# x1 split by parity and plane ahead of a convolution: a new layout, order and engine

**Profiler page.** One profiled execution on the slowest core, in us unless ns is written; L12 is line 12 of the kernel. 1 busy time (PEld: TensorE's weight loads), 2 busy tenths in 40 slices (PEclk: granted clock), 3 DMA queues, 4 the chain that ended last, 5 costly groups with the idle time before them and its releaser, 6 DMA issues.

```text
span 1159.3 us, 14382 instructions
## 1 busy us (share of the span) xinstructions
PE 894.5 (77%) x5467; PEld 492.8 (43%) x5467; DVE 823.6 (71%) x972; ACT 562.3 (49%) x474; POOL 83.5 (7%) x79
## 2 busy tenths in 40 slices
PE   7896868669999999997999999300000199999998
PEld 6775757544444444443444444100000144444443
DVE  6376668678977787779877788988889545555552
ACT  1124323335233333338688777499889233333440
POOL 2236371200000000000000000000000000000000
PEclk9988888889999999999999999755555599999999
DMA  9477555700442242247687887559993213333331
GB/s 345 175 247 218 164 169 157 227 1 19 159 168 92 105 164 95 86 171 290 243 321 276 325 322 288 230 183 391 426 425 139 92 59 118 118 120 124 124 121 53
DMA packets 64682, 218.79 MB, mean 189 GB/s; under 512 B 4801, under 2 KB 20545, under 8 KB 50561
## 3 DMA queue, kind: packets, MB, share of 16 engines
q1 hardware_dynamic: 64640, 218.26, 51.9%
HBM read 119.54 MB, written 98.70 MB: 188 GB/s over the span
## 4 chain that ended last, share of the span: by engine, by line
PE 60%; issue 16%; DVE 8%; ACT 3%; DMA 2%; POOL 1%; SPq 0%; DVEq 0%; ACTq 0%; POOLq 0%
PE bank L1565 30%; PE bank L1626 20%; PE bank L1490 3%; PE bank L1578 3%; PE bank L1582 1%; PE bank L1463 1%; DVE sb_st_lo L964 1%; DVE sb_st_hi L963 1%; POOL sb_arena L1386 1%; ACT sb_arena L1158 1%; ACT sb_arena L1259 1%; DMA x_rows<-sb_arena 1%; DMA sb_wd_region<-in_L_ffn_w_gate 1%; DVE sb_arena L1000 1%; DMA sb_arena<-x_halves 1%
## 5 line engine op out<-in xcount | busy, mean ns | idle before, releaser
L1565 PE MATMUL bank<-sb_arena 128*128 128x512 f16 x1920 | 420.0, 380 | 4.6 <-ACT sb_arena L1234 4.2
L1565 PEld LDWEIGHTS bank<-sb_arena 128*128 (+1 forms) x1920 | 187.2, 98 | 227.8 <-ACT sb_arena L1234 5.2
L1626 PE MATMUL bank<-sb_wd_region,sb_arena 128*128 128x512 f16 x1056 | 229.8, 381 | 0.0
L1626 PEld LDWEIGHTS bank<-sb_wd_region,sb_arena 128*128 128x128 f16 x1056 | 103.8, 98 | 125.7 <-issue 2.2
L1614 PE MATMUL bank<-sb_dgS,sb_ones 128*128 128x128 f32 x8 | 3.2, 498 | 186.4 <-DVEq L1094 186.4
L1217 ACT ACTIVATE sb_arena<-bank,sb_gS 128x512 f32<-128x512 f32 x88 | 60.5, 687 | 151.2 <-PE bank L1565 130.0
L963 DVE TENSOR_REDUCE sb_st_hi<-sb_arena 128x1 f32<-128x2048 f32 x44 | 100.2, 2278 | 2.2 <-ACT sb_arena L1217 2.2
L964 DVE TENSOR_REDUCE sb_st_lo<-sb_arena 128x1 f32<-128x2048 f32 x44 | 100.1, 2276 | 0.0
L1490 PE MATMUL bank<-sb_wd_region,sb_arena 128*128 128x128 f16 x1536 | 98.2, 228 | 0.0
L1490 PEld LDWEIGHTS bank<-sb_wd_region,sb_arena 128*128 128x128 f16 x1536 | 95.8, 103 | 4.5 <-issue 1.3
L1353 ACT ACTIVATE sb_arena<-sb_arena 128x2816 f16<-128x2816 f32 x16 | 40.8, 2550 | 88.6 <-DVE sb_arena L1072 88.6
(11 more groups left out here) (170 smaller groups left out, 1098.4 us busy)
## 6 DMA issues: line engine op xcount, KB each, us to landing
gate_raw<-sb_arena SPq DMA_DIRECT2D x11, 2048.0 KB, 6.3
sb_arena<-gate_raw SPq DMA_DIRECT2D x22, 1024.0 KB, 7.8
gated_raw<-sb_arena SPq DMA_DIRECT2D x20, 1024.0 KB, 4.1
sb_arena<-gated_raw SPq DMA_DIRECT2D x20, 1024.0 KB, 8.8
up_raw<-sb_arena SPq DMA_DIRECT2D x9, 2048.0 KB, 9.2
sb_arena<-up_raw SPq DMA_DIRECT2D x18, 1024.0 KB, 10.5
product_raw<-sb_arena SPq DMA_DIRECT2D x10, 1024.0 KB, 8.7
sb_arena<-product_raw SPq DMA_DIRECT2D x16, 640.0 KB, 6.0
```

The lines of the kernel that those rows point to most:

```text
L1565: last = T.matmul(dst, lhs, rhs_of(xh * KT + k), start=(n == 0), stop=(n == 3 * KT - 1))
L1626: last = T.matmul(bank[s * DT + t][:, :], hd[:, s, o_:o_ + P], wdT[:, m, wh], start=(n == 0), stop=(n == 3 * MT - 1))
```

**Timings so far.**

| what | value |
|---|---|
| time, median of 3 | 1170.0 us (1163.76 to 1174.62) |
| the profiled execution's own time | 1161.1 us |
| span of the profiled execution | 1159.3 us |
| PE busy | 894.5 us (77%) |
| DVE busy | 823.6 us (71%) |
| ACT busy | 562.3 us (49%) |
| POOL busy | 83.5 us (7%) |
| mean granted TensorE clock | 0.89 of full speed |
| first convolution matmul | 76.4 us |
| first gate projection | 254.0 us |

**Computes.**

```python
# x (128, 32, 512) f32: 4096 rows of 512; cond_128 (128, 128)
# L0_cond: a mixture of 8 1x1 convolutions, weights att by an MLP on cond
h = gelu(gelu(emb @ W0 + b0) @ W1 + b1)
att = softmax(h @ W2 + b2)
agg_w = einsum('bk,koi->boi', att, weight)
out = einsum('boi,bih->boh', agg_w, x) + (att @ bias_k)[:, :, None]
# L0_ffn: 4 experts of rank 16, two of them by rank of the logits
logits = out @ Wr.T
gates = softmax(keep the top 2 of logits)
delta = sum_e gates_e * ((out @ A_e.T) @ B_e.T) * SCALE
x1 = x + delta
# L1_cond: a grouped convolution of 9 taps along the 512 positions, plus ctx(cond)
y = conv1d(x1, w, pad=4, groups=4) + ctx[:, :, None] + bias
# L1_ffn: gate and up projections to 1376, down again to 512; every tensor is
# quantised by its range over the whole tensor, the weights in blocks of 32
result = x1 + qffn(y)
```

**Change tried.** On the host, the positions of x, of the columns of B and of the rows of the down weight are put in the order (parity, plane, index), and the result is put back in order. So x1 comes out of the delta matmul in the order in which the halves are stored, and the high and low halves are made from contiguous reads. The low halves move from GpSimd to VectorE. The gated middle has two buffers, and the gates of a group are made one step earlier; TensorE turns the gated middle ahead of the first tile of a step and runs delta behind it. Of z0, steps 5 to 7 move into the convolutions; the first gate rows are loaded and quantised later, and so is ctx. The reduction in the first mixture becomes three adds.

```diff
+def by_plane(v):
+    return np.ascontiguousarray(v.reshape(v.shape[:-1] + (H // 4, 2, 2)).swapaxes(-1, -3)).reshape(v.shape)
...
-        gmid = at(o, [GT, ER], F32)
+        gmid = [at(o + i * GT * ER * 4, [GT, ER], F32) for i in range(2)]
...
+        MIX_IN = {1: 2, 3: 3}
+        Z0_AFTER = {0: (1, 5), 1: (3, 6), 2: (3, 7)}
...  SyncE
             sp.dma_start(cst[:, :], a["consts"]).then_inc(s_cst, 16)
-            load_gate_rows(0)
...
-            load_gate_rows(1)
+            for m in range(2):
+                load_gate_rows(m)
...  VectorE
                 .then_inc(s_ev, 1)
-            prep_gate(0)
             dve.wait_ge(s_pe, PE_AT["logits"])
...
-            ch.then(V.tensor_reduce(mixacc[:, 0], mix_terms.rearrange("p k n -> p n k"), AX.X, ALU.add))
+            for n in (4, 2):
+                ch.then(V.tensor_tensor(mix_terms[:, 0:n], mix_terms[:, 0:n], mix_terms[:, n:2 * n], ALU.add))
+            ch.then(V.tensor_tensor(mixacc[:, 0], mix_terms[:, 0], mix_terms[:, 1], ALU.add))
...
+            def x1_low(s):
+                dve.wait_ge(s_hi0, s * PARITY + PARITY)
+                if s:
+                    dve.wait_ge(s_hw[(s - 1) % 2], (s - 1) // 2 * 32 + 32)
+                for a_ in range(PARITY):
+                    src = xres[s % 2][:, :, a_ * H // 2:(a_ + 1) * H // 2].rearrange("p t (q n) -> p t q n", q=2)
+                    inner = [h[:, a_].rearrange("p (t q) n -> p t q n", t=SUP)[:, :, :, 1:PLANE - 1] for h in (hiS, loS)]
+                    V.tensor_tensor(inner[1], src, inner[0], ALU.subtract).then_inc(s_lo0, 1)
...
             for s in range(2):
                 add_delta(s)
+                x1_low(s)
...  ctx, moved behind x1_low(1)
+            prep_gate(0)
+            z_out(1)
+            gates(1)
             prep_gate(1)
...
             for s in range(STEPS):
-                if s % 2 == 0 and s // 2 + 1 < GROUPS:
-                    z_out(s // 2 + 1)
-                    gates(s // 2 + 1)
+                if s + 2 < STEPS:
+                    add_delta(s + 2)
                 if s:
                     y_range(s - 1)
                 if s + 2 < STEPS:
-                    add_delta(s + 2)
-                units_ = PREPS.get(s, ())
-                for m in units_:
+                    x1_low(s + 2)
+                if s in MIX_IN:
+                    z_out(MIX_IN[s])
+                    gates(MIX_IN[s])
+                for m in PREPS.get(s, ()):
                     prep_gate(m)
...  ScalarE
-                src = xres[s % 2].rearrange("p t (n q r) -> p r t q n", q=2, r=PARITY)
                 for a_ in range(PARITY):
+                    src = xres[s % 2][:, :, a_ * H // 2:(a_ + 1) * H // 2].rearrange("p t (q n) -> p t q n", q=2)
                     inner = hiS[:, a_].rearrange("p (t q) n -> p t q n", t=SUP)[:, :, :, 1:PLANE - 1]
-                    A.activation(inner, src[:, a_], ACT.Copy).then_inc(s_hi0, 1)
+                    A.activation(inner, src, ACT.Copy).then_inc(s_hi0, 1)
...  GpSimd
-            for s in range(STEPS):
-                if s in (0, 3, 5):
-                    mix(s // 2 + 1)
-                x1_low(s)
+            for g in range(1, GROUPS):
+                mix(g)
...  TensorE
             pe.wait_ge(s_mixp, 16)
-            z0(0, 0)
-            z0(0, 1)
             pe.wait_ge(s_ev, EV_AT["attexp"])
...
-            z0(0, 2)
-            z0(0, 3)
+            for s in range(2):
+                for t in range(SUP):
+                    z0(s, t)
...
+            mixed(0)
+            for t in range(SUP):
+                z0(2, t)
...  ctx
-            for s in (1, 2):
-                for t in range(SUP):
-                    z0(s, t)
-            mixed(0)
+            pe.wait_ge(s_ev, EV_AT["bT"])
+            pe.wait_ge(s_act, ACT_AT["sumaw"])
+            turn_gated(0)
+            turn_gated(1)
+            delta(0)
+            delta(1)
             for t in range(SUP):
                 z0(3, t)
-            pe.wait_ge(s_ev, EV_AT["bT"])
-            pe.wait_ge(s_act, ACT_AT["sumaw"])
-            pe.wait_ge(s_ev, EV_AT["ctx_hi"])
-            turn_gated(0)
-            delta(0)
+            mixed(1)
             for t in range(SUP):
                 z0(4, t)
-            turn_gated(1)
-            delta(1)
-            for s in (5, 6, 7):
-                for t in range(SUP):
-                    z0(s, t)
 
             for s in range(STEPS):
-                if s % 2 == 0 and s // 2 + 1 < GROUPS:
-                    mixed(s // 2 + 1)
+                if s + 2 < STEPS:
+                    turn_gated(s + 2)
                 for t in range(SUP):
                     convolve(s, t)
-                    if s + 2 < STEPS:
-                        if t == 1:
-                            turn_gated(s + 2)
-                        if t == 2:
-                            delta(s + 2)
+                    if t == 0 and s + 2 < STEPS:
+                        delta(s + 2)
+                    if t == 1 and s in MIX_IN:
+                        mixed(MIX_IN[s])
+                    if Z0_AFTER.get(s, (None,))[0] == t:
+                        for i in range(SUP):
+                            z0(Z0_AFTER[s][1], i)
                     m = TURNS[s].get(t)
                     if m is not None:
                         turn_gate(m)
```

More of the change, by code:

```diff
@@ L82, with by_position @@
 M_END = M_B + H
+def by_plane(v):
+    return np.ascontiguousarray(v.reshape(v.shape[:-1] + (H // 4, 2, 2)).swapaxes(-1, -3)).reshape(v.shape)
+def by_position(v):
+    return np.ascontiguousarray(v.reshape(v.shape[:-1] + (2, 2, H // 4)).swapaxes(-1, -3)).reshape(v.shape)
 def packed(v):
@@ L102, in packed @@
     mix[:, M_SIDE:M_B] = v["fside_S_0"][None, :]
-    mix[:, M_B:M_END] = np.tile(v["L0_ffn_B"].transpose(0, 2, 1).reshape(ER, H), (2, 1))
+    mix[:, M_B:M_END] = np.tile(by_plane(v["L0_ffn_B"].transpose(0, 2, 1).reshape(ER, H)), (2, 1))
     w = v["L1_cond_weight"]
@@ L115, in packed @@
     return {"consts": constants(), "cond_pack": cond, "mix_pack": mix, "taps": taps.reshape(P, KK * CHAN),
-            "x_turned": np.ascontiguousarray(v["x"].reshape(TOK, H).T)}
+            "x_turned": np.ascontiguousarray(v["x"].reshape(TOK, H).T), "x": by_plane(v["x"]),
+            "L1_ffn_w_down": np.ascontiguousarray(by_plane(v["L1_ffn_w_down"].T).T)}
 PE_SETUP = ["h1", "h2", "logits", "attrep", "attT", "aggb", "sumaw", "ctx"]
@@ L215, in build @@
         o += GT * AWN * 4
-        gmid = at(o, [GT, ER], F32)
-        o += GT * ER * 4
+        gmid = [at(o + i * GT * ER * 4, [GT, ER], F32) for i in range(2)]
+        o += 2 * GT * ER * 4
         mixbd = at(o, [GT, P], F32)
@@ L538, in _ @@
                 sp.wait_ge(s_hw[i], pair * 32 + 32)
+                if s == 1:
+                    sp.wait_ge(s_ev, EV_AT["ctx_lo"])
                 if s >= 2:
@@ L858, in gates @@
                 ch.then(V.tensor_tensor(ex, ex, by_e(inv), ALU.mult))
-                if g:
-                    dve.wait_ge(s_gt, g * 2)
-                V.tensor_tensor(gmid.rearrange("p t (e r) -> p t e r", e=EXP_N),
+                if g >= 2:
+                    dve.wait_ge(s_gt, g * 2 - 2)
+                V.tensor_tensor(gmid[g % 2].rearrange("p t (e r) -> p t e r", e=EXP_N),
                                 zbuf[:, :, 0:ER].rearrange("p t (e r) -> p t e r", e=EXP_N),
@@ L878, in y_range @@
                 ch(V.tensor_reduce(st_lo[:, col:col + 1], v, AX.X, ALU.min))
+            dve.wait_ge(s_act, ACT_AT["sumaw"])
             z_out(0)
@@ L883, in _ @@
                 add_delta(s)
+                x1_low(s)
+            dve.wait_ge(s_pe, PE_AT["ctx"])
+            ch.then(V.tensor_tensor(ctxf[0:STEPS].rearrange("p (i o) -> p i o", o=CHAN),
+                                    bank[5][0:STEPS, :].rearrange("p (i o) -> p i o", o=CHAN),
+                                    side[0:STEPS].unsqueeze(1).broadcast_to([STEPS, H // CHAN, CHAN]), ALU.add))
+            V.tensor_copy(ctxrow[0:STEPS], ctxf[0:STEPS]).then_inc(s_ev, 1)
+            dve.wait_ge(s_ev, EV_AT["ctx_hi"])
+            V.tensor_tensor(ctxrow[CHAN:CHAN + STEPS], ctxf[0:STEPS], ctxrow[0:STEPS], ALU.subtract).then_inc(s_ev, 1)
+            prep_gate(0)
+            z_out(1)
+            gates(1)
             prep_gate(1)
@@ L1138, in z0_out @@
                 A.activation(z0s[:, s * SUP:(s + 1) * SUP].rearrange("p t n -> p (t n)"),
-                             bank[s % 2][:, 0:SUP * AWN], ACT.Copy).then_inc(s_z0e, 1)
+                             bank[s % 2 if s < 5 else 5][:, 0:SUP * AWN], ACT.Copy).then_inc(s_z0e, 1)
             def gates_exp(g):
@@ L1167, in _ @@
             z0_out(0)
+            z0_out(1)
             act.wait_ge(s_pe, PE_AT["aggb"])
@@ L1171, in _ @@
             A.activation(sumaw, bank[4][:, 0:AWN], ACT.Copy).then_inc(s_act, 1)
-            z0_out(1)
             z0_out(2)
             gates_exp(0)
+            gmid_out(0)
+            gmid_out(1)
+            x1_high(0)
             z0_out(3)
-            gmid_out(0)
```

(69 more changed lines are left out.)

**Effect.** Change in run time: -3.1%.

| | before | after |
|---|---|---|
| median time | 1166.88 us (1161.13 to 1174.62) | 1131.89 us (1127.91 to 1132.7) |
| ratio after to before | | 0.9689, 95% interval 0.9623 to 0.9755 |
| span of the profiled execution | 1159.3 us | 1130.3 us |
| first convolution matmul | 76.4 us | 76.4 us |
| last convolution ends, about | 245.3 us | 213.7 us |

The kernel became 35.0 us faster by the medians. The executions of the kernel before lie mostly near 1161 or near 1170 us, and the profiled one took 1161.1 us, so the two traces show 29.0 of the 35.0 us. The stretch from the first to the last convolution became 31.6 us shorter (168.9 to 137.3); what follows the first projection took 905.3 us before and 907.8 us after.

The account below looks back on a forecast made before the run. It took the bound to be a chain round the engines that leaves PE waiting 42.7 us among the convolutions; about 35 us goes, the earlier start adds nothing, sum about -35: 1136 us, 1119 to 1158 in 8 of 10 cases.

Parts of the forecast that it names:

- The bound: Convolution stretch, 169.60 us: neither PE nor DVE fills it; about 35 of PE's 42.7 us of waiting goes, off the end.
- The two waits that it named: PE's waits between convolutions: 11.49 us for a mixture GpSimd finished late, 6.89 us for a gather of the halves.
- The earlier start: Setup: first convolution some 10 us earlier as z0 matmuls leave, but they return between convolutions; worth nothing by itself.
- The first half: Setup: the first convolution begins some 10 us earlier, because the z0 matmuls of steps 5 to 7 leave it.
- The second half: Between the convolutions: the z0 matmuls of steps 5 to 7, 11.60 us, come back as PE work.
- The making of the halves: Each step: two POOL passes for low halves, 5.3 us, become two DVE passes of about 2.3 us together.
- VectorE's 14 us: Convolution stretch: six of the eight low halves, about 14 us, are added to DVE's 117.86 us, against the gain.
- The other side: Convolution loop: DVE becomes the chain, steps wait for it as for GpSimd, 14 us added: about 1182 us; slower 0.04.
- main term: Convolution stretch: most of PE's 42.7 us of waiting goes, about 35 us, and comes off the end.

**Why the prediction was right, and where it was not.**

The main cause: TensorE's waits between the first and the last convolution fell from 42.0 to 7.9 us, and two parts of the change did it, the new order and the new layout. The order alone, with the old layout and GpSimd, took 1144.7 us; the layout alone, in the kernel before, took 1144.7 us; both together, with the low halves still on GpSimd, took 1123.4 us (before: 1169.3 us). That is about 25 us each by the medians, and 14.6 and 17.0 us by the profiled executions, which is what the traces can account for. The move of the low halves to VectorE is no cause of the gain: it cost 8.5 us by the medians (6.8 us by the start of the first projection in the traces), and the changed kernel stands at 1131.9 us. Which piece of the new order gives how much was not taken apart.

- **The bound.** The prediction said that neither engine fills the stretch of the convolutions, that PE waits there for 42.7 us, and that about 35 us of this would go. It was 34 us (42.0 to 7.9), and it did come off the end, since the projections cannot begin before the range of y is known. The two waits that it named went to nothing: 11.49 us for a mixture, 6.89 us for a gather. But these are 18.4 of the 42.0 us. Another 17.7 us were waits for weight rows that VectorE was still quantising, and such waits the prediction counted as a new cost; they fell to 5.0 us. That 35 and 34 agree so well is in part luck. So is the agreement of the totals: the two traces differ by 29.0 us, 31.6 us from the convolutions less 2.5 us behind them, and what the other 6 us of the 35.0 between the medians are, no trace shows.
- **The earlier start.** The prediction said that the first convolution would begin some 10 us earlier, and that the z0 matmuls of 11.6 us would come back between the convolutions. The first half failed: it began at 76.4 us as before, after a wait of 12.78 us for the gates of the second group. These now have to be there before the loop begins, and VectorE came to them late, behind two steps' low halves, the context row and the first weight rows. With the gates placed ahead of those rows alone, the start came at 69.9 us and the time was 1126.5 us. The second half held (11.2 us), but the sum hardly felt it: the granted clock in the stretch rose from 0.88 to 0.97. A group of 48 matmuls takes 2.84 us at a granted clock of 1.00 and took 4.33 us behind the wait of 12.78 us, where the clock was 0.61; before, five groups behind waits of 4.8 to 11.5 us took 3.9 to 4.8 us. So PE's work rose by 2.5 us and not by 11. Two terms were missed, the lost start (10 us) and the clock (8.7 us), and they nearly cancelled.
- **The making of the halves.** The prediction named two ACT passes of 2.05 us and let only the low halves shrink, 5.3 to 2.3 us, by going to VectorE. Two passes there took 2.6 us, nearly as said. But the engine was not the gain. Contiguous reads shorten the passes wherever they run (ACT 2.05 to 1.05 us, GpSimd 2.66 to 2.10, VectorE 2.06 to 1.32), and the halved ACT passes had no term in the sum. Put back alone, the old layout cost 20.5 us in the changed kernel. In the old order the new layout made one step's halves 3.1 us shorter and saved 17.0 us by the traces: the first convolution began 2.9 us earlier, the third group's mixture was there 8.9 us earlier and the last gather that was waited for 16.9 us earlier. So the chain seems to have run through the halves five or six times, an estimate from these times; its links were not followed one by one.
- **VectorE's 14 us.** The prediction named them against the gain and took nothing off for them. VectorE's busy time in the stretch rose by only 3.5 us (117.2 to 120.7). The low halves added 14.7 us, and the range of the down weight, which came into the stretch, 3.7; the gates of one group, which left it, took some 6 us out, and the weight rows took 9.0 us less, though one tile more was made. Most of what the rows gained comes from two tiles of before, whose last two instructions met GpSimd's passes and took 5.66 us in place of 1.12. The new order keeps these apart even with the low halves on GpSimd, but VectorE then meets the passes elsewhere: it is busy 120.75 us of the stretch without making any low halves. So the move neither cost VectorE time in the loop nor saved it any. Its price was paid in the setup: with the low halves on GpSimd the first convolution began at 67.4 us in place of 76.4.
- **The other side.** The prediction's way to a slower kernel, about 1182 us, was that VectorE becomes the chain itself (its 14 us on top of 1170.0 would be 1184). Every wait that is left does end on VectorE, yet they are 7.9 us. A version with the new layout and VectorE's low halves in the old loop order took 1172.2 us, with waits of 30.6 us for the gates, so that outcome was not far. That the order alone kept it away is not shown, because in that version the low halves and the gates of one group also stood behind the weight rows in VectorE's queue.

The total was right (1136 us foretold, 1131.9 us measured), and so was the mechanism of its main term: PE's waits went, and what they gave came off the end. The make-up of that term was right in part, and the credit among the parts of the change was not: the layout was given too little, the engine too much.

**What to carry to other kernels.**

Where two engines are each busy three quarters of a stretch, look for the pass that sits between them in every step and ask what it costs per element: reordering data on the host so that it reads contiguously was worth about as much here as a new order of the whole loop. Before moving work to an engine, look at what stands behind it in that engine's queue at the start of the loop, not only at its busy share in the loop: 11 us of halves and waits ahead of one gate computation delayed the first convolution by 9 us here. And add the clock to the sum when waits go: here the work behind the waits got shorter too, by about 8.7 us.

**What the runs showed of the hardware.**

- A read of f32 with a step of four elements (16 bytes) doubled an ACT pass of 1024 elements, 2.05 against 1.05 us, took VectorE from 1.32 to 2.06 us and GpSimd from 2.10 to 2.67. The Trainium skill, "SBUF — State Buffer", section "Door 1: The DMA port swizzle", says that consecutive accesses to a 16-byte line run at full bandwidth if at least two fall on each line, and that one can step four f32 for free. The trace agrees with the first and not with the second: a step of four f32 leaves one access on each line, and it was not free on any of the three engines. A step of two f32, with two accesses on each line, was not run here.
- With the low halves back on GpSimd, a VectorE instruction of 0.28 us that met a GpSimd pass of 2.1 us lasted 2.15 us, until that pass was through; with the old layout, whose strided passes take 2.67 us, the same kind took up to 2.72 us. The Trainium skill, "SBUF — State Buffer", section "Who interferes with whom", says that a VectorE instruction with two SBUF inputs and a GpSimd instruction that reads SBUF contend, and that the second to issue is blocked until the first ends; the trace agrees.
